# Attention over a graph: row sums as two matmul columns, ELU and residual base on ScalarE, mean square from the variance

## What was changed

- gh and gl get two more columns (1.0 and -1.0 in gh, 0 in gl). The product then holds the row total and its negative. The 1026 columns are three thirds of 342, in three PSUM banks, the one with the totals first; the separate row-sum reduction and matmul go. It is 90 matmuls of 342 columns a tile instead of 60 of 512.
- ScalarE reads each third out twice, as relu(h) and relu(-h), and takes exp(-relu(-h)). VectorE adds that, less 1, and relu(h) to x.
- The mean square is computed from the variance by one-element-wide GpSimd operations. VectorE makes (x - mean) * norm_weight; ScalarE scales it to the token and makes the base as x * (1 + rstd) - mean * rstd.
- The token of tile t-1 is finished within ScalarE's step t; its transposes and logits come two tiles later instead of three.

```diff
--- before.py
+++ after.py
 W_BYTES = K * D * 4
-G_BYTES = T * D * 4
+DG = D + 2
+G_BYTES = -(-T * DG * 4 // 32) * 32
...
+    THIRD = DG // 3
+    BANKS = [2, 0, 1]
+    width = lambda b: THIRD if b < 2 else D - 2 * THIRD
     with ExitStack() as ctx:
...
-        sums = ps("sums", [128, 2])
-        logit_ps = ps("logit_ps", [128, EXPERTS])
+        acc = [[ps(f"acc{u}{b}", [128, 512]) for b in range(3)] for u in range(2)]
+        turned_banks = [ps(f"turned{r}", [128, 512]) for r in range(2)]
+        turned = [bank[:, 0:4 * P].rearrange("p (k n) -> p k n", n=P) for bank in turned_banks]
+        logit_ps = turned_banks[1][0:P, 4 * P:4 * P + EXPERTS]
 
         once = sem("once")
-        part_sum_ready = sem("part_sum_ready")
         made = sem("made")
...
 
                     sp.wait_ge(weight_ready, t + 2)
                     load_counts(t + 3, 1 - u)
-                if not (fixed(t) and t == 0):
-                    store_token(t - 1, 1 - u)
+                store_token(t, u)
                 sp.wait_ge(base_ready, t + 1)
...
@@ -1526,11 +1525,14 @@
         @block.gpsimd
         def _(pool):
             pool.iota(square[:, :], pattern=[[1, P]], base=0, channel_multiplier=-1).then_inc(made, 1)
-            pool.memset(power[:, :], -0.5).then_inc(made, 1)
-            pool.memset(eps[:, :], 1e-5).then_inc(made, 1)
-            pool.memset(eps_rms[:, :], 1e-6).then_inc(made, 1)
-            pool.memset(ones[:, :], 1.0).then_inc(made, 1)
-            pool.wait_ge(made, 5)
+            for tile, value in ((power, -0.5), (eps, 1e-5), (eps_rms, 1e-6), (one, 1.0), (zero, 0.0)):
+                pool.memset(tile[:, :], value).then_inc(made, 1)
+            for c, sign in enumerate((1.0, -1.0)):
+                pool.memset(eps_two[:, c:c + 1], sign * 1e-5).then_inc(made, 1)
+                pool.memset(gh[0:P, :, D + c:D + c + 1].bitcast(F32), sign).then_inc(made, 1)
+            pool.memset(gl[0:P, :, D:DG].bitcast(F32), 0.0).then_inc(made, 1)
+            pool.wait_ge(made, 11)
             pool.wait_ge(al_ready, 3)
 
             def edge_z(t, u):
...
-
-                pool.wait_ge(moments_ready, t + 1)
-                pool.tensor_tensor(rstd[u][:, :], moments[u][:, 1:2], eps[:, :], ALU.add).then_inc(pool_step, 1)
-                pool.wait_ge(pool_step, 2 * t + 1)
-                pool.tensor_tensor(rstd[u][:, :], rstd[u][:, :], power[:, :], ALU.pow).then_inc(rstd_ready, 1)
+                done = [0]
+                def then(ins):
+                    done[0] += 1
+                    ins.then_inc(pool_step, 1)
+                    pool.wait_ge(pool_step, 8 * t + done[0])
                 if not fixed(t) or t + 3 < T:
                     edge_z(t + 3, 1 - u)
-
-                pool.wait_ge(meansq_ready, t + 1)
-                pool.tensor_tensor(rrms[u][:, :], meansq[u][:, :], eps_rms[:, :], ALU.add).then_inc(pool_step, 1)
-                pool.wait_ge(pool_step, 2 * t + 2)
-                pool.tensor_tensor(rrms[u][:, :], rrms[u][:, :], power[:, :], ALU.pow).then_inc(rrms_ready, 1)
-
-                pool.tensor_tensor(x[u][:, :], x[u][:, :], y[u][:, :], ALU.add).then_inc(base_ready, 1)
+                mean, var = moments[u][:, 0:1], moments[u][:, 1:2]
+                pool.wait_ge(moments_ready, t + 1)
+                if not (fixed(t) and t < 2):
+                    pool.wait_ge(token_ready, t - 1)
+                    pool.wait_ge(base_ready, t - 1)
+                then(pool.tensor_tensor(var_part[u][:, :], var, eps[:, :], ALU.add))
+                then(pool.tensor_tensor(rstd[u][:, :], var_part[u][:, :], power[:, :], ALU.pow))
+                then(pool.tensor_tensor(meansq[u][:, :], var, rstd[u][:, :], ALU.mult))
+                then(pool.tensor_tensor(meansq[u][:, :], meansq[u][:, :], rstd[u][:, :], ALU.mult))
+                then(pool.tensor_tensor(meansq[u][:, :], meansq[u][:, :], eps_rms[:, :], ALU.add))
+                then(pool.tensor_tensor(rrms[u][:, :], meansq[u][:, :], power[:, :], ALU.pow))
+                pool.tensor_tensor(both[u][:, :], rstd[u][:, :], rrms[u][:, :], ALU.mult).then_inc(both_ready, 1)
+                then(pool.tensor_tensor(base_scale[u][:, :], rstd[u][:, :], one[:, :], ALU.add))
+                then(pool.tensor_tensor(mean_part[u][:, :], mean, rstd[u][:, :], ALU.mult))
+                pool.tensor_tensor(base_bias[u][:, :], zero[:, :], mean_part[u][:, :], ALU.subtract).then_inc(bias_ready, 1)
 
             for t in range(3):
...
+                if not (fixed(t) and t < 2):
+                    act.wait_ge(acc_ready, 3 * t - 3)
                 act.activation(ph[u][:, :, :], weight[:, :, :], ACT.Copy).then_inc(ph_ready, 1)
 
             def turn(t):
                 act.wait_ge(turned_ready, t + 1)
...
+            def make_token(t, u):
+                act.wait_ge(both_ready, t + 1)
+                act.wait_ge(centred_ready, t + 1)
+                act.activation(token[u][:, :], token[u][:, :], ACT.Copy, scale=both[u][:, 0:1]).then_inc(token_ready, 1)
+            def make_base(t, u):
+                act.wait_ge(bias_ready, t + 1)
+                act.activation(x[u][:, :], x[u][:, :], ACT.Identity, bias=base_bias[u][:, 0:1],
+                               scale=base_scale[u][:, 0:1]).then_inc(base_ready, 1)
+            def evict(t, u, n):
+                b = BANKS[n]
+                cols = slice(b * THIRD, b * THIRD + width(b))
+                act.wait_ge(acc_ready, 3 * t + n + 1)
+                if n == 0:
+                    act.wait_ge(rtotal_ready, t + 1)
+                    if not (fixed(t) and t == 0):
+                        act.wait_ge(elu_ready, t)
+                        act.wait_ge(x3_ready, t)
+                act.activation(h[u][:, cols], acc[u][b][0:P, 0:width(b)], ACT.Relu, scale=rtotal[u][:, 0:1])
+                act.activation(low[:, cols], acc[u][b][0:P, 0:width(b)], ACT.Relu, scale=rtotal[u][:, 1:2]).then_inc(acc_free, 1)
 
             def step(t, u, q):
                 ahead = not fixed(t) or t + 2 < T
                 if ahead:
                     edge_exp(t + 2)
-                act.wait_ge(acc_ready, 2 * t + 2)
-                act.wait_ge(rtotal_ready, t + 1)
-                for j in range(2):
-                    act.activation(h[u][:, j * H:(j + 1) * H], acc[u][j][0:P, :], ACT.Copy, scale=rtotal[u][:, 0:1]).then_inc(h_ready, 1)
+                if not (fixed(t) and t < 3):
+                    logit(t - 3)
+                evict(t, u, 0)
+                if not (fixed(t) and t < 1):
+                    make_token(t - 1, 1 - u)
+                    make_base(t - 1, 1 - u)
+                if not (fixed(t) and t < 2):
+                    turn(t - 2)
+                evict(t, u, 1)
+                evict(t, u, 2)
+                act.wait_ge(acc_free, 3 * t + 3)
+                act.activation(low[:, :], low[:, :], ACT.Exp, scale=-1.0).then_inc(exp_ready, 1)
                 if ahead:
                     edge_high(t + 2, u)
-                act.wait_ge(low_ready, t + 1)
-                act.activation(low[:, :], low[:, :], ACT.Exp).then_inc(exp_ready, 1)
-                if not (fixed(t) and t < 3):
-                    logit(t - 3)
-                if not (fixed(t) and t < 2):
-                    turn(t - 2)
-                act.wait_ge(y_ready, t + 1)
-
-                act.activation(low[:, :], y[u][:, :], ACT.Square, scale=D ** -0.5, accum_out=meansq[u][:, 0:1]).then_inc(meansq_ready, 1)
 
             for t in range(2):
                 edge_exp(t)
                 edge_high(t, t)
             tiles(act, step)
             logit(T - 3)
-            for t in (T - 2, T - 1):
-                turn(t)
-                logit(t)
+            turn(T - 2)
+            make_token(T - 1, 1)
+            make_base(T - 1, 1)
+            logit(T - 2)
+            turn(T - 1)
+            logit(T - 1)
 
...
@@ -1632,45 +1677,29 @@
             def edge_weight(t, u, q):
                 dve.wait_ge(e_ready, t + 1)
                 dve.wait_ge(counts_loaded[u], 16 * q + 16)
-                dve.wait_ge(part_sum_ready, t)
+                dve.wait_ge(pl_ready, t)
 
...
-                dve.tensor_reduce(part_sum[u][:, :], weight[:, :, :].rearrange("p k s -> p s k"), AX.X, ALU.add).then_inc(part_sum_ready, 1)
-
-            def make_token(t, u, q):
-                dve.wait_ge(rrms_ready, t + 1)
-                if not (fixed(t) and t < 2):
-
-                    dve.wait_ge(token_stored[u], 16 * q)
-                    dve.wait_ge(turned_ready, t - 1)
-                dve.scalar_tensor_tensor(token[u][:, :], y[u][:, :], rrms[u][:, 0:1], nw_row[:, :], ALU.mult, ALU.mult).then_inc(token_ready, 1)
 
             def step(t, u, q):
                 ahead = not fixed(t) or t + 2 < T
                 if ahead:
                     edge_leaky(t + 2, u)
-                dve.wait_ge(sums_ready, t + 1)
-                dve.tensor_scalar(total[u][:, :], sums[0:P, 0:1], 1e-5, None, ALU.add).then_inc(total_ready, 1)
```

(142 more changed lines are left out.)

## The computation

```python
# L1_gnn (input is the layer-normed x, output is added to x)
h = x @ W
al, ar = h @ a_l, h @ a_r
e = exp(-leaky_relu(al[src] + ar[dst], 0.1))
rowsum = segment_sum(e, src)
h_prime = segment_sum(e[:, None] * h[dst], src) / (rowsum[:, None] + 1e-5)
x = x + elu(h_prime)
# L1_ffn begins: n = layernorm(x), token = rmsnorm(n) * norm_weight, logits = token @ router.T
# its residual adds to x + n, the base
```

## The kernel as it stood

| what | us |
|---|---|
| whole kernel, median of 3 (lowest, highest) | 1806.14 (1802.59, 1808.28) |
| profiled execution, its own time | 1803.21 |
| profiled execution, span | 1801.5 |
| TensorE busy in the span | 1584.1 |
| first att_acc matmul starts | 1165.9 |
| last att_acc matmul group ends, at the start of the next logit matmuls | 1341.77 |
| last logits read out of PSUM starts | 1371.00 |
| store of the logits issued | 1373.75 |
| TensorE waits on att_total for the row sum, 4 times | 9.8 |
| 8 token transposes on TensorE (one tile) at full clock | 1.07 |
| 16 logit matmul instructions (one tile), clock full or half | 1.81 or 3.53 |

### Profiler output for the unedited kernel

How to read it: one execution, slowest core, us unless ns; L and a number is a source line. 1 busy time by engine, 2 the same in 40 slices (tenths; PEclk the granted TensorE clock), 3 DMA queues, 4 the chain that set the end, 5 groups by cost and what they waited for, 6 DMA issues and landing times. The chain is left out here.

```text
span 1801.5 us, 24047 instructions
## 1 busy us (share of the span) xinstructions
PE 1584.1 (88%) x7651; PEld 1294.0 (72%) x7652; DVE 760.9 (42%) x1331; ACT 407.3 (23%) x635; POOL 438.8 (24%) x487
## 2 busy tenths in 40 slices
PE   1999999699999989999889999598983399979996
PEld 0676676577777867777668878477762299979995
DVE  7766664200023231000534565478775533353311
ACT  2112211200012121000200211123333044553421
POOL 5000000011114672223322100123333133342322
PEclk9999999899999999999989999799995599999998
DMA  3233332632236444333432310112224175786433
GB/s 122 98 104 95 113 98 81 228 111 101 107 137 232 186 165 146 144 128 131 172 126 86 117 53 31 63 59 109 109 101 151 65 223 147 206 238 190 93 70 81
DMA packets 62882, 226.00 MB, mean 125 GB/s; under 512 B 17403, under 2 KB 18171, under 8 KB 60663
## 3 DMA queue, kind: packets, MB, share of 16 engines
q1 hardware_dynamic: 44832, 159.43, 25.1%
q0 software_dynamic: 9888, 35.67, 8.2%
q10 hardware_dynamic: 8116, 30.29, 5.1%
HBM read 148.40 MB, written 76.98 MB: 125 GB/s over the span
## 5 line engine op out<-in xcount | busy, mean ns | idle before, releaser
L782 PE MATMUL dense_own<-wh,dense_xt 128*125 128x512 f32 x480 | 192.9, 402 | 2.9 <-issue 1.8
L784 PE MATMUL dense_own<-wh,dense_xt 128*125 128x512 f32 x480 | 190.3, 396 | 0.0
L783 PE MATMUL dense_own<-wl,dense_xt 128*125 128x512 f32 x480 | 189.7, 395 | 0.0
L338 PE MATMUL dense_agg<-gh,counts 125*125 125x512 f32 x400 | 160.9, 402 | 22.5 <-DVE gl L726 12.3
L300 DVE TENSOR_TENSOR dense_y<-dense_own,dense_mean 125x512 f32<-125x512 f32 x40 | 25.8, 686 | 326.5 <-PE dense_own L347 326.1
L339 PE MATMUL dense_agg<-gl,counts 125*125 125x512 f32 x400 | 159.7, 399 | 0.0
L1332 PE MATMUL neigh_counted<-graph_hot_src,graph_hot_dst 128*125 128x416 f16 (+1 forms) x612 | 123.2, 356 | 13.9 <-DVE graph_hot_src L1274 13.9
L345 PE MATMUL dense_own<-wh,dense_xt 128*125 128x512 f32 x320 | 127.3, 398 | 4.3 <-DVE wl L142 4.3
L347 PE MATMUL dense_own<-wh,dense_xt 128*125 128x512 f32 x320 | 127.0, 397 | 0.0
L346 PE MATMUL dense_own<-wl,dense_xt 128*125 128x512 f32 x320 | 126.4, 395 | 0.0
L1332 PEld LDWEIGHTS neigh_counted<-graph_hot_src,graph_hot_dst 128*125 128x125 f16 x612 | 76.4, 139 | 59.9 <-DVE graph_hot_src L1274 41.9
(11 more groups left out here) (306 smaller groups left out, 3273.0 us busy)
## 6 DMA issues: line engine op xcount, KB each, us to landing
dense_xt<-xt SPq DMA_DIRECT2D x20, 1000.0 KB, 5.0
expert_up_raw<-in_gate_up_t SPq DMA_DIRECT2D x16, 1056.0 KB, 5.1
counts<-counts_by_src SPq DMA_DIRECT2D x20, 610.4 KB
xt<-neigh_xt SPq DMA_DIRECT2D x10, 1000.0 KB, 10.2
xt<-dense_xt SPq DMA_DIRECT2D x10, 1000.0 KB, 8.8
dense_x<-x SPq DMA_DIRECT2D x20, 500.0 KB
dense_raw<-in_w_self ACTq DMA_DIRECT2D x16, 512.0 KB
expert_down_raw<-in_down_t SPq DMA_DIRECT2D x16, 512.0 KB, 6.4
```

The source lines that it names most:

```text
L338: pe.matmul(d.agg[u][j][0:P, :], d.counts[:, k, :], d.gh[0:P, k, cols], start=k == 0, stop=False)
L782: pe.matmul(d.own[u][j][0:P, :], d.xt[u][:, 0, k, :], d.wh[:, k, cols], start=k == 0, stop=False)
L783: pe.matmul(d.own[u][j][0:P, :], d.xt[u][:, 0, k, :], d.wl[:, k, cols], start=False, stop=False)
L784: return pe.matmul(d.own[u][j][0:P, :], d.xt[u][:, 1, k, :], d.wh[:, k, cols], start=False, stop=k == K - 1)
```

## Expected

The prediction took VectorE and its round trip with ScalarE and GpSimd as the bound, TensorE afterwards. Sums ending 7 to 10 us earlier and a tail of 18 instead of 29.4 gave 15 to 21 us: 1788 us, range 1780 to 1798.

## Timing with the edit

New time over old: 1.0113, so slower.

The changed kernel takes 1826.38 us (median of 4 runs, 1822.51 to 1827.93) against 1804.69 us for the kernel before beside it: a ratio of 1.0113, interval 1.0094 to 1.0131, so it is 1.1% slower.

What follows compares the result with a forecast made beforehand.

Steps and rivals of the forecast that it cites:

- the pace: Attention sums: TensorE was to set it, 17.0 us a tile, including about 1.2 of transposes and 1.7 of logits.
- one loop beside it: Attention tile: exp over VectorE's passes (8.1 us), back over ScalarE's eight (8.5), and handoffs; about 17.2 us, just fits.
- 342-column matmuls: TensorE's sums: 90 x 0.155 us a tile against 60 x 0.23 before, so the same cost.
- the stretch of sums: Attention sums: ten tiles, two without transposes, plus 3 us cold start; end near 1332 to 1335, 7 to 10 us earlier.
- the tail from the last sum to the last read of logits: Behind the last sum: read-out, exp, VectorE, GpSimd, token, transposes and logits; about 18 us instead of 29.4.
- The rival named in advance: TensorE's sums: narrower matmuls paced by 186 ns weight loads, adding 28 us against 18 saved, 1815 us; slower given 0.04.
- The chain of seven up to the token's scale: GpSimd's small operations in the tail behind the last sum: 3.5 us.

## Afterwards

### Why the prediction was wrong

The prediction was 1788 us, a gain of 18; the kernel took 1826.4 us against 1804.7, a loss of 22.

- **The main cause: TensorE waits for the read of the logits, in a loop of 23.9 us a tile.** With three PSUM banks for each of two tiles, the logits had to move into a bank that the token transposes also write, so the transposes of tile t-2 now wait until ScalarE has read the logits of tile t-3. ScalarE does that behind the exp of the edge weights of tile t+2, which waits for VectorE, which waits for ELU's exp, which waits for TensorE's last third. From the trace: ELU's exp to the edge exp 9.4 us, to the read 1.15, to the transposes 0.3, these 1.6 until the next matmul, to the read-out of the last third 10.5, to the next exp 1.0, in all 23.9 us. With that 0.16 us read put ahead of the exp, and nothing else, the kernel took 1804.5 us, 21.9 less: as much as the whole loss. With the read put still later, the period became 27.2 us and the kernel 1860.6 us. In the changed kernel's last two tiles, where no exp stands ahead of the read, the period is 16.75 us.
- **What the equal time hides.** With the read moved the kernel took as long as the kernel before, but not by the same parts: in the profiled executions the sums took 180.4 us (175.9 before, 205.1 in the changed kernel), the tail to the store of the logits 21.8 (32.0 before), and the sums began at 1172.0 (1165.9 before). In all six profiled executions with the changed attention layer they began later than before, by 0.9 to 6.4 us. The forecast had put this at nothing; with one profiled execution of each kernel it is not shown whether the change does it, and no cause was found.
- **What one wait costs.** Of the 7.1 us between 23.9 and 16.75, 5.5 are TensorE's wait. Of the rest, 0.8 is the transposes, started 1.56 us ahead of the next matmul instead of 0.77, and 0.8 is the first six matmuls behind them (1.80 us instead of 1.02). In the stretch with the wait the granted clock was 0.69, in the next 3.5 us 0.75, then 1.00: TensorE, idle until the transposes started, had fallen from the 2.4 to the 1.2 GHz level and rose again.
- **Why banks must be waited for.** The Trainium skill (PSUM — Partial Sum Buffer, section "PSUM bank collisions raise a hardware error") says that PSUM is to be guarded by bank and quadrant and not by address, because TensorE writing and ScalarE reading one bank at once is an error even at different columns. By that rule the logits at columns 500 to 507 cannot be read while the transposes fill columns 0 to 499. No run here shows the error; the price of the guard is what the trace shows.
- **The step that failed.** The forecast let TensorE set the pace at 17.0 us a tile and checked one loop beside it, from ELU's exp over VectorE and back over ScalarE, 17.2 us, which "just fits". It left out the wait that the change added to the transposes, with the place of the read in ScalarE's order. That joins half of the one loop to two thirds of TensorE's tile, and the sum is 24, not 17.
- **A second step, hidden behind the first: the transfers.** The forecast gave the one in-order transfer queue no time. In it the load of x waits until the store of a base has landed, and the edge counts are loaded behind x. The changed kernel issues the token's store about 1 us ahead of the base's, where 8.2 us lay between them, and with only the logit read moved x was loaded 14.1 us after the base's store was issued instead of 7.5. VectorE then waited 60.5 us for counts, the period was 19.6 us, and the time that of the kernel before. With counts loaded one step sooner as well it was 1796.6 us. With the load of x no longer behind the store either, at the same bytes moved, it was 1789.4 us. That the neighbouring store makes the base's slower is inferred from the rows; no run separates the two.
- **What was right.** The 342-column matmuls come every 0.157 us (estimated 0.155), and their weight loads, 0.186 us each, do not pace them. With the waits on the logit read, the counts and x all away, the period is 16.76 us (17.0 forecast) and the stretch of sums 167 us (166 to 169 forecast); in the changed kernel itself the tail from the last sum to the last read of logits is 19.2 us against 29.4 before (18 forecast). Without those waits 1789.4 us came out where 1788 had been forecast, but in a kernel that stores the token in place of the base; the best one with the full output took 1796.6 us. The costs of the arithmetic were right; the order of the waits was not looked at.
- **The rival named in advance** (slower because narrower matmuls are paced by their weight loads, 1815 us) named the right direction, and only by luck: the matmuls came every 0.157 us, closer than their weight loads are long.

### What to carry to other kernels

When a change needs another PSUM bank, ask which two tenants now share one, and follow the wait that this adds to where the release stands in the other engine's program order; a 0.16 us read behind a blocked instruction cost 22 us here. A loop check must go round through every engine with every new wait in it. And when an engine gets faster, or two stores come to stand next to each other, look at the in-order transfer queue: the largest wait on a transfer was slack in the changed kernel (moving that load alone gave 3.5 us) and the next limit once the first wait was gone (7.9 us).

### What the runs showed that was not expected

GpSimd's one-element operations are often longer beside a busy VectorE. The power for rstd took 1.65 us in one tile, beside VectorE's pass that makes pl (1251.14 to 1252.59), and 1.40 in the last, beside its pass for the token; the same operation on the next value took 0.55 us. The chain of seven up to the token's scale took 5.4 us in this tile; in the last tile, for which 3.5 had been estimated, it took 3.4. From the timeline of the changed kernel:

```profile
1249.94 1.28 DVE L1715 SCALAR_TENSOR_TENSOR att_token<-att_x,att_moments,att_nw_row 125x1024 f32<-125x1024 f32 x1
1250.04 1.23 POOL L1561 TENSOR_TENSOR att_var_part<-att_moments,att_eps 125x1 f32<-125x1 f32 x1 [15.76 <-DVE att_moments L1709]
...
1251.35 1.65 POOL L1562 TENSOR_TENSOR att_rstd<-att_var_part,att_power 125x1 f32<-125x1 f32 x1
...
1254.63 0.55 POOL L1567 TENSOR_TENSOR att_rrms<-att_meansq,att_power 125x1 f32<-125x1 f32 x1
```

The addition of eps took 1.23 us beside VectorE's pass of 1.28 us; additions of the same size took 0.19 us where VectorE ran no long pass. It is no fixed price: in the last tile the addition of eps took 0.19 us though VectorE's pass had started 0.05 us before it. The Trainium skill (GPSIMD Engine Reference, in its table of specifications) says that GpSimd shares its SBUF interfaces with VectorE and contends with instructions that have two SBUF inputs; the rows above agree, the one of 0.19 us does not. In this tile it cost nothing, since ScalarE's read-out ahead of the token ended later (1256.18) than the chain (1255.45).

A store of a base of 0.5 MB held the queue longer in the changed kernel, where the token's store stands right ahead of it: up to 7.5 us before, up to 13.3 us after, by the waits of the load of x on that store.
